# A loop over six of eight tiles written out, with every wait on a constant

### Which function is being tuned?

```python
e = jnp.stack([tbl_0[ids[:, 0]], ..., tbl_38[ids[:, 38]]], axis=1)   # 1024 x 39 x 16
x0 = xk = e
for W in (f0, f1, f2):            # 39*39 x 128, 128*39 x 128, 128*39 x 128
    z = jnp.einsum('bfd,bgd->bfgd', x0, xk).reshape(b, f * g, d)
    xk = jnp.einsum('bpd,pm->bmd', z, W)
    outs.append(xk)
z = jnp.sum(jnp.concatenate(outs, axis=1), axis=-1)
h = jnp.concatenate([z, dense_ctx], axis=1)
h = jnp.maximum(h @ W_top1 + b_top1, 0.0)
h = jnp.maximum(h @ W_top2 + b_top2, 0.0)
y = h @ W_top3
```

### What does the change do?

The helper that runs a tile's program on each engine no longer puts tiles 1 to 6 into a loop of the engine. It calls the same function eight times while the program is built, so the tile number is a plain integer everywhere. The engines' programs become eight tiles long in place of three, the values waited for and the offsets into tensors become constants, and some waits that the functions leave out for small integer tile numbers are left out in tile 1 too. What is computed, and its order on each engine, stay.

```diff
-        def tiles(eng, body):
-
-
-            body(0, True, 1)
-            with eng.Fori(1, TILES - 1) as t:
-                body(t, False, 1)
-            body(TILES - 1, False, 0)
+        def tiles(body):
+
+
+            for t in range(TILES):
+                body(t, t == 0, int(t < TILES - 1))
...
-            tiles(sp, body)
+            tiles(body)
...
-            tiles(pool, body)
+            tiles(body)
...
-            tiles(act, body)
+            tiles(body)
...
-            tiles(dve, body)
+            tiles(body)
...
-            tiles(pe, body)
+            tiles(body)
```

### Where does the old version spend its time?

One profiled execution on the slowest core, in us unless ns is written; L12 is line 12 of the kernel. 1 busy time (PEld: TensorE's weight loads), 2 busy tenths in 40 slices (PEclk: granted clock), 3 DMA queues, 4 the chain that ended last, 5 costly groups with the idle time before them and its releaser, 6 DMA issues. The chain is left out here.

```text
span 1267.8 us, 21957 instructions
## 1 busy us (share of the span) xinstructions
PE 1222.9 (96%) x5659; PEld 989.4 (78%) x5659; DVE 1093.6 (86%) x863; ACT 1045.5 (82%) x3730; POOL 931.1 (73%) x962
## 2 busy tenths in 40 slices
PE   6799999999999999999999999999999999999989
PEld 6477788877788777877778777887778777887777
DVE  2398899799979999799988999799997999889991
ACT  2388898899878998799978998799987999789961
POOL 7589887788886888588886888778886888873200
PEclk9799999999999999999999999999999999999999
DMA  6715556545555555555555556555555455553200
GB/s 190 210 28 78 80 81 81 81 23 72 79 78 78 81 80 59 52 61 80 76 81 79 67 40 73 73 75 80 81 81 72 24 74 78 79 80 12 42 17 1
DMA packets 778830, 90.61 MB, mean 71 GB/s; under 512 B 750504, under 2 KB 757160, under 8 KB 778496
## 3 DMA queue, kind: packets, MB, share of 16 engines
q1 hardware_dynamic: 768190, 84.42, 49.3%
q0 software_dynamic: 10240, 2.58, 1.7%
q10 hardware_dynamic: 322, 2.82, 0.6%
HBM read 76.47 MB, written 8.72 MB: 67 GB/s over the span
## 5 line engine op out<-in xcount | busy, mean ns | idle before, releaser
L640 ACT ACTIVATE scaled<-ring,x0r 128x128 f32<-128x128 f32 x3456 | 967.5, 489 | 137.3 <-PE ring L959 107.9
L813 DVE TENSOR_REDUCE x<-scaled 128x64 f32<-128x2560 f32 x256 | 718.7, 2808 | 0.1
L955 PE MATMUL ring<-W1h,x1h 128*128 128x512 f32 (+1 forms) x1280 | 544.8, 426 | 25.9 <-ACT scaled L640 18.9
L959 PE MATMUL ring<-W1h,x1l 128*128 128x512 f32 (+1 forms) x1280 | 496.5, 388 | 0.0
L956 PE MATMUL ring<-W1l,x1h 128*128 128x512 f32 (+1 forms) x1280 | 494.8, 387 | 0.0
L476 POOL DMA_INDIRECT emb<-in_tables,idx x320 | 315.3, 985 | 80.2 <-issue 76.8
L796 DVE TENSOR_TENSOR scaled<-ring,x0r 128x512 f32<-128x512 f32 x384 | 262.6, 684 | 110.3 <-PE ring L959 105.6
L955 PEld LDWEIGHTS ring<-W1h,x1h 128*128 128x128 f32 x1280 | 241.7, 189 | 104.6 <-ACT scaled L640 46.6
L488 POOL TENSOR_TENSOR moved<-moved 128x512 f32<-128x512 f32 (+1 forms) x217 | 281.6, 1298 | 19.0 <-DMA moved<-rows 17.4
L959 PEld LDWEIGHTS ring<-W1h,x1l 128*128 128x128 f32 x1280 | 240.9, 188 | 49.8 <-DVE x1l L769 0.4
L956 PEld LDWEIGHTS ring<-W1l,x1h 128*128 128x128 f32 x1280 | 242.0, 189 | 42.3
(11 more groups left out here) (85 smaller groups left out, 553.1 us busy)
## 6 DMA issues: line engine op xcount, KB each, us to landing
moved<-rows SPq DMA_DIRECT2D x96, 512.0 KB, 5.9
moved<-rows SPq DMA_DIRECT2D x93, 78.0 KB
rows<-emb SPq DMA_DIRECT2D x96, 72.0 KB
emb<-in_tables,idx POOLq DMA_INDIRECT x320
moved<-rows SPq DMA_DIRECT2D x64, 40.0 KB
W<-in_w SPq DMA_DIRECT2D x1, 2496.0 KB
W<-in_w ACTq DMA_DIRECT2D x1, 2496.0 KB
x0r<-rows SPq DMA_DIRECT2D x120, 19.5 KB, 8.5
```

The costliest lines, as they stand in the source:

```text
L640: last = nc.scalar.activation(scaled[:, i % 2, pair, :, j2], ring[u % RING][:, (f - a) * CROSS:(f - a + 1) * CROSS], ACT.Copy, scale=x0r[: ...
L813: nc.vector.tensor_reduce(x2[:, i % X2_RING, cols], scaled[:, i % 2, :, cols, :].rearrange("p q m j -> p m q j"), AX.XY, ALU.add).then_inc ...
L955: nc.tensor.matmul(dst, x1h[:, g % 2, c], W1h[:, w], start=True, stop=False)
L959: nc.tensor.matmul(dst, x1l[:, g % 2, c], W1h[:, w], start=False, stop=True).then_inc(unit_made, 1)
```

### How long did it take before?

| | |
|---|---|
| time, median of 3 | 1271.28 us (1271.23 to 1272.72) |
| the profiled execution | 1269.58 us |
| its span in the profile | 1267.8 us |
| TensorE matmuls | 1222.9 us busy, 96% of the span |
| VectorE | 1093.6 us, 86% |
| ScalarE | 1045.5 us, 82% |
| GpSimd | 931.1 us, 73% |
| mean granted TensorE clock | 0.993 of full |
| instructions in the profile | 21957 |

### What was predicted before the run?

TensorE was taken as the bound, so only what idles it or lengthens a matmul counts. From 1271.28 us, 6.4 us off for five back edges gave 1264.9 us; predicted 1265.0 us, range 1261.0 to 1269.0 us.

### Faster or slower?

The edit saved 1.0% of the run time.

| | before | after |
|---|---|---|
| time, median | 1271.99 us (1271.23 to 1272.72, 4 runs) | 1258.89 us (1257.91 to 1259.87, 4 runs) |
| ratio to before | | 0.9897, 95% interval 0.988 to 0.9914 |
| span in the profile | 1267.8 us | 1256.1 us |
| instructions in the profile | 21957 | 18748 |

The kernel became 13.1 us faster, twice what was forecast, and left the range at its lower end. Gone are 3719 register and branch instructions of the computed waits and the loops, and 510 plain semaphore instructions have come in, so that 3209 fewer are left.

What follows compares the result with a forecast made beforehand.

Steps and rivals of the forecast that it cites:

- TensorE sets the time, and what leaves it idle counts: Inside the loop TensorE is busy nearly always at full clock; only its idling or longer matmuls can move the end.
- The computed waits cost TensorE nothing by themselves: A unit's first matmul, carrying the wait, takes 432 ns in the loop and 430 ns in the last tile; counted as nothing.
- Five back edges at 1.28 us each, 6.4 us: At the loop's back edges TensorE idles 1.48 us on average; less about 0.2 us ordinary waits, five edges make 6.4 us.
- The stall at the back edge is ScalarE's: At one back edge ScalarE stands still 3.25 us; TensorE, needing the ring bank it empties, idles 1.60 us behind it.
- VectorE could hold back a part of the gain: VectorE, busy 8.00 of 8 us at one back edge, could hold back part, so 6.4 us is nearer the top.
- The rival, that the longer straight program has to be brought in for each tile and an engine runs dry: Three stalls in each of six tiles, 1.48 us each reaching TensorE: 26.6 us lost, end 1291.5 us; chance of slower 0.06.

### Why was the prediction right in direction and half the size?

The main cause of the gain is ScalarE's back edge, the branch from the end of its loop to the top, behind which ScalarE stood still. With the loop put back on ScalarE alone the kernel took 1267.37 us against 1258.89 us with no loop, which is 8.5 of the 13.1 us. With every engine looped but ScalarE it took 1262.96 us, 9.1 us less than with all loops. The forecast was a gain of 6.4 us. Two steps failed: the back edges were sized too small, and the computed waits, put at nothing, cost 3.9 us by way of GpSimd.

A tile has 16 slots, counted from 0; slot 0 follows the back edge. Slots are measured from the start of TensorE's first matmul in one to that in the next.

- **TensorE sets the time, and what leaves it idle counts.** Right. It is 96% busy before and 97% after, and the gain lies between its matmuls.

- **The computed waits cost TensorE nothing by themselves.** Right for TensorE's own: its first matmul took 432 ns in the loop and 430 ns behind it, and with loops on all engines but ScalarE nearly every slot without a collision of VectorE and GpSimd kept its length. Wrong for the kernel, as the question was asked of TensorE alone. The instructions also sat in GpSimd's queue, and there they cost about 0.2 us in slots where GpSimd had no time to spare. GpSimd's multiply came 0.8 us later by slot 12 of a tile and held VectorE's subtraction of two SBUF tensors for 2.3 us in place of 1.4 us. VectorE can make up for the 1.4 us there but not for the 2.3 us, so TensorE lost 0.65 us in slot 13 of each of six tiles, 3.9 us. This term was missing from the sum. With the loop back on GpSimd alone the long subtractions came back in five tiles of six, and the kernel took 1264.63 us, 5.7 us more than with no loop.

  The collision itself is read from the traces: the subtraction ended 0.56 us after GpSimd's multiply in both kernels, even where it had begun 0.45 us ahead of it, and the whole run's sum of it was 88.4 us before and 80.5 us after.

- **Five back edges at 1.28 us each, 6.4 us.** The mechanism was right and the size was off: they were worth 1.76 us each, 8.8 us. The 1.28 us was read as TensorE's idle time in windows of 8 us. Each wait also hides 0.16 us under the modelled end of the matmul ahead (0.39 us shown, 0.23 us from start to start). An edge brings two waits, and behind each the next matmul follows after 0.33 us with no idle time shown, so some 0.6 us an edge stayed out of sight. Luck made the miss smaller: the three edges looked at cost 1.60, 2.25 and 1.94 us, more than the mean of all five. The distance between the first matmuls of neighbouring slots hides nothing: 10.56 to 11.36 us behind an edge, 9.10 to 9.13 us without one.

- **The stall at the back edge is ScalarE's.** Right: it was read from ScalarE's 3.25 us of idle time at one edge. Whether the other engines had it too was not asked. They did not: 0.06 to 0.27 us from branch to next instruction on the four others, 4.34 to 5.15 us on ScalarE. No run shows what ScalarE waits for there; two show where the stall does not come. With one instruction at the top of its loop that announces the branch, and every loop and computed wait kept, the kernel took 1261.76 us at a ratio of 0.9929, and the stall was 0.36 to 0.41 us. A loop of a few instructions at the same five places cost nothing that shows: 1259.38 us at a ratio of 0.9909, beside 0.9897 without it, 0.13 us from branch to next instruction, and 9.10 to 9.13 us for the slots behind.

  The number of instructions in a pass does not by itself pick ScalarE out: one tile of the loop has 625 on ScalarE, 244 on VectorE, 210 on GpSimd and 1569 on TensorE in the trace of before, and TensorE went on after 0.06 us. The instruction packets do set the two apart: TensorE's queue shows none from 331.5 to 1087.9 us, through five passes of its loop, and each pass of ScalarE's loop has seven packets of 8192 bytes in q14, and six with the branch announced. But they don't show the wait: a packet begins 2.9 to 3.7 us behind each of ScalarE's five branches, and one also begins 2.0 to 3.5 us behind the announced branches, which do not stall.

- **VectorE could hold back a part of the gain.** It did, though not as forecast. Of the 12.7 us gained in slots 0 and 13, 2.2 us came back in other slots of the six tiles, and 1.4 us of that is the same collision at a new place: in slot 0 of tiles 1, 3 and 4 VectorE's subtraction now met GpSimd's multiply and took 1.83 to 2.38 us, and slot 1 grew from 10.11 to between 10.33 and 10.77 us. Tile 1 has no back edge ahead of it, and with every engine looped but ScalarE, where the edges cost nothing either, tiles 1 and 2 showed it and tiles 3 and 4 did not. So it belongs to where the two engines happen to meet, not to the edges.

- **The rival, that the longer straight program has to be brought in for each tile and an engine runs dry.** It did not happen. TensorE's instruction packets, of 16384 bytes each, rose from 19 to 45 and now come in every tile, and outside slot 1, whose growth has another cause, only slot 14 of one looped tile is more than 0.15 us longer after.

What stays open: the medians differ by 13.1 us and the spans of the two traces by 11.7 us. Tile 0, which has the same program in all kernels, took 154.3 us before and 152.1 us after, but between 152.1 and 156.8 us over eight traces, so its 2.3 us can't be put down to the change; it comes from TensorE's waits for copied rows in slots 10 and 14, and TensorE's first matmul of the second layer, 1.5 us later after, takes that much of it back. In the trace with the loop on GpSimd alone, tiles 1 to 6 were 7.2 us longer than after: 3.2 us more in slots 13, 4.6 us in slots 10 and 14, mostly waits for such rows, and 0.8 us in slots 9, with 1.4 us less in slots 1. Why those rows came late is not known.

### What carries over to other kernels?

When a loop's edge costs time, look in the queues for the time from each engine's branch to its next instruction. Here it was 4.3 to 5.2 us on one engine and 0.06 to 0.27 us on the others, and 0.13 us on that same engine in a loop of a few instructions. There an announced branch on that engine alone is the change to try first: it got 8.3 of the 13.1 us that writing the whole loop out got. Ask of register instructions not only what they cost the engine that sets the time, but what they delay on the engines that feed it: about 0.2 us in each of a few slots on GpSimd became a collision on VectorE and 0.65 us a tile on TensorE. Size a stall by the distance between the starts of the same instruction in two passes, not by idle time.

### What did the runs show of the hardware that was not expected?

- TensorE, with 1569 instructions in a pass, went round its loop five times with no instruction packet in its queue from 331.5 to 1087.9 us, while with ScalarE's 625 each pass had seven packets of 8192 bytes in q14 and ScalarE needed 4.3 to 5.2 us for the first instruction after each branch.
- The branch announced at the top of the pass took that to 0.4 us, though the announcement comes some 145 us ahead of the branch.
- A VectorE subtraction of 0.68 us took up to 2.4 us beside GpSimd's multiply, though it had begun up to 0.54 us ahead of it. It ended 0.56 us behind the multiply, and the multiply itself stayed at 1.30 us.
